# Spreading 1/den by DMA, and the projection by batch element, in a gated two-layer cross-attention kernel

## What was changed

The product that spreads 1/den is gone, and so are its matrix, the high and low parts of 1/den, and eight uses of banks 0 to 3. For each batch element the DMA queue of SyncE stores the 16 rows of 1/den in DRAM and loads them again, each row broadcast to 64 partitions, into one of two buffers `rb`; VectorE multiplies `qT` of that element by it (`a_norm`), and the projection goes by batch element, in two parts each. The rows of den are ordered so that the heads of one half lie together. In the list of steps the input load of the next group (`n_load`) is at the head of the pass, the turning of the next inputs (`n_turn`) before the last element's den, the V projection of element 0 after the first scores of both attentions, the V projections of attention 2 and their masked copies apart, and the turn of attention 2's context (`a_c3t`) after the projection. Some steps are named anew, so that each engine's part can stand at its own place.

```diff
@@ -119,7 +118,8 @@
         probs_all = sb("probs", [P, 4, 4, N])
         probs = probs_all[0:S]
         rden = a_f32[:, 0, :]
-        rden_hi, rden_lo = sb("rden_hi", [P, TOK], F32R), sb("rden_lo", [P, TOK], F32R)
+        rb = sb("rb", [P, 2, PAIRS, N])
+        rden_rows = [nc.dram_tensor(f"rden_rows{i}", [2, PAIRS, N], F32).ap() for i in range(2)]
 
         xs = sb("xs", [P, 4, GB, D])
         x1, x2, x3, x_out = (xs[:, i] for i in range(4))
...
@@ -199,20 +198,17 @@
         for i in range(PAIRS):
             use(("q", i), [2, 3, 0, 1][i % 4])
         for i in range(PAIRS):
-            if i == PAIRS - 3:
-                for j in range(2):
-                    use(("v", 0, j), j)
             use(("k", i), [2, 3, 0, 1, 0, 1, 2, 3][i])
         for b in range(GB):
             for c in range(4):
                 use(("s", b, c), c)
+            for j in range(2 if b == 0 else 0):
+                use(("v", 0, j), j)
             for i in range(2 if b + 1 < GB else 0):
                 use(("v", b + 1, i), i)
             for i in range(2):
                 use(("av", b, i), 2 + i)
             use(("den", b), 4)
-        for i in range(PAIRS):
-            use(("spread", i), i % 4)
         use("wo", 4)
         use("c3T", 3)
         use(("xT", 0), 4)
...
@@ -368,40 +364,48 @@
         def steps():
 
 
-            yield from [("a_xb",), ("a_q", 0)]
-            for i in range(4):
-                yield from [("a_q", 1 + i), ("b_g2", i)]
-            yield from [("a_q", 5), ("a_q", 6), ("b_down2",), ("a_q", 7)]
+            yield from [("a_xb",), ("n_load",), ("a_q", 0)]
+            yield from [("a_q", 1), ("a_q", 2), ("b_g2", 0), ("b_g2", 1), ("b_g2", 2), ("b_g2", 3)]
+            yield from [("a_q", 3), ("a_q", 4), ("b_down2",), ("a_q", 5), ("a_q", 6), ("a_q", 7)]
             for i in range(4):
                 yield ("a_k", i)
-            yield from [("b_ln3_stats",), ("b_ln3",), ("a_k", 4), ("b_k1",), ("a_v", 0), *[("b_v1", b) for b in range(GB)], ("b_turn3",), ("b_kmask",)]
-            yield from [("a_k", 5), ("a_k", 6), ("b_q1",), ("a_k", 7), ("b_scores", 0), ("b_shift", 0), ("b_exp", 0)]
+            yield from [("b_ln3_stats",), ("b_ln3",), ("a_k", 4), ("b_k1",), ("b_kmask",)]
+            for b in range(GB - 1):
+                yield from [("b_v1", b), ("b_vd", b)]
+            yield from [("a_k", 5), ("b_turn3",), ("a_k", 6), ("a_k", 7), ("b_q1",), ("b_v1", GB - 1)]
+            yield from [("b_scores", 0), ("b_shift", 0), ("b_vd", GB - 1), ("a_scores", 0)]
+            yield from [("a_exp", 0, 0), ("a_exp", 0, 1), ("a_exp", 0, 2), ("b_exp", 0), ("a_exp", 0, 3), ("a_v", 0), ("a_vc", 0)]
             for b in range(GB):
-                yield from [("a_scores", b), ("b_probs", b)]
+                if b > 0:
+                    yield from [("a_scores", b), *[("a_exp", b, c) for c in range(4)]]
+                yield from [("b_probs", b), ("a_clamp", b), ("b_sums", b)]
                 if b + 1 < GB:
-                    yield ("a_v", b + 1)
+                    yield from [("a_v", b + 1), ("a_vc", b + 1)]
+                else:
+                    yield ("n_turn",)
                 if b == 0:
                     yield ("a_late", 0)
-                yield from [("a_den", b), ("b_mix", b)]
+                yield ("a_den", b)
                 if b + 1 < GB:
                     yield from [("b_scores", b + 1), ("b_shift", b + 1)]
-                yield from [("a_av", b), ("a_rden", b)]
+                yield ("b_mix", b)
+                yield from [("a_rden", b), ("a_av", b)]
                 if b < 3:
                     yield [("n_norm_stats",), ("n_norm",), ("a_late_up2",)][b]
+                if b > 0:
+                    yield ("a_norm", b - 1)
                 if b + 1 < GB:
                     yield ("b_exp", b + 1)
             yield from end_steps()
 
         def end_steps():
-            yield from [("b_merge",), ("a_spread", 0), ("a_spread", 1), ("a_spread", 2), ("a_spread", 3), ("b_merge_turn",)]
-            yield from [("a_wo", 0), ("a_spread", 4), ("a_wo", 1), ("a_spread", 5), ("b_out1",), ("b_ln4_stats",), ("a_wo", 2)]
-            yield from [("a_spread", 6), ("b_ln4",), ("a_wo", 3), ("a_spread", 7), ("a_wo", 4), ("a_wo", 5), ("b_turn4",), ("a_wo", 6), ("a_wo", 7)]
-            yield ("b_gate",)
+            yield from [("b_merge",), ("a_wo", 0, 0), ("b_merge_turn",), ("a_wo", 0, 1), ("a_norm", 3), ("b_out1",), ("b_ln4_stats",)]
+            yield from [("a_wo", 1, 0), ("a_wo", 1, 1), ("a_wo", 2, 0), ("a_wo", 2, 1), ("b_ln4",), ("a_wo", 3, 0), ("a_wo", 3, 1), ("a_c3t",), ("b_turn4",), ("b_gate",)]
             for i, name in enumerate(up4_order):
                 if i == 2:
                     yield ("b_gate_turn",)
                 yield ("b_dT",) if name == "dT" else ("b_up4", name[1])
-            yield from [("a_x1",), ("b_bc", 0), ("b_bc", 1), ("n_turn",), ("a_late", 1), ("a_late", 2)]
+            yield from [("a_x1",), ("b_bc", 0), ("b_bc", 1), ("n_affine",), ("a_late", 1), ("a_late", 2)]
             yield from [("b_down4", EB + j) for j in range(SB)]
             for i in range(EB):
                 yield ("b_down4", i)
...
@@ -445,7 +450,7 @@
                     if t is not None and name in pieces and not (name in SETUP and groups["b"] is not None):
                         pieces[name](t, *more)
 
-            schedule([("n_norm_stats",), ("n_norm",), ("a_setup",), ("n_turn",), ("n_split",), ("a_weights",)], {"n": 0, "a": 0, "b": None})
+            schedule([("n_norm_stats",), ("n_norm",), ("a_setup",), ("n_turn",), ("n_affine",), ("n_split",), ("a_weights",)], {"n": 0, "a": 0, "b": None})
             schedule(steps(), {"n": 1, "a": 0, "b": None})
             for t in range(G - 1):
                 schedule(steps(), {"n": t + 2 if t + 2 < G else None, "a": t + 1, "b": t})
...
@@ -498,9 +503,8 @@
             sp.dma_start(b2col[0:M, :], f_b2.rearrange("(p a) -> p a", a=1)).then_inc(s_wout, 16)
             load_b(0)
 
-            def n_norm_stats(t):
-                if not (isinstance(t, int) and t == 0):
-                    load_a(t)
+            def n_load(t):
+                load_a(t)
 
             def a_c3(t):
                 if t + 1 < G:
...
@@ -510,8 +514,20 @@
                 wait_moved(sp, "down4", t)
                 sp.dma_start(out[bass.ds(t * GB, GB)].rearrange("b p d -> p b d"), x_out[:]).then_inc(sems["out_stored"], 16)
 
+            def a_rden(t, b):
+                wait_moved(sp, ("den", b), t)
+                wait(sp, f"rb{b % 2}_loaded", t, 32 * (b // 2))
+                for s in range(2):
+                    rows = slice(64 * s + 28, 64 * s + 28 + PAIRS)
+                    sp.dma_start(rden_rows[b % 2][s], rden[rows, b * N:(b + 1) * N]).then_inc(sems["rden_stored"], 16)
+                wait(sp, "rden_stored", t, 32 * (b + 1))
+                wait(sp, "av_normed", t, b - 1)
+                for s in range(2):
+                    sp.dma_start(rb[64 * s:64 * s + 64, b % 2], rden_rows[b % 2][s].partition_broadcast(64))\
+                        .then_inc(sems[f"rb{b % 2}_loaded"], 16)
+
             sp.sem_inc(sems["out_stored"], 16)
-            run(sp, {"n_norm_stats": n_norm_stats, "a_c3": a_c3, "b_out": b_out})
+            run(sp, {"n_load": n_load, "a_rden": a_rden, "a_c3": a_c3, "b_out": b_out})
             wait(sp, "out_stored", G - 1, 32)
 
         @block.gpsimd
...
@@ -747,16 +757,13 @@
                 cols_b = slice(b * N, (b + 1) * N)
                 wait_full(dve, ("den", b), t)
                 dve.reciprocal(rden[:, cols_b], bank(("den", b))[:, cols_b]).then_inc(moved_of(("den", b)), 1)
-                wait_moved(dve, ("den", b), t)
-                dve.tensor_copy(rden_hi[:, cols_b], rden[:, cols_b]).then_inc(sems["rden_hi_ready"], 1)
-                wait(dve, "rden_hi_ready", t, b + 1)
-                split(rden_lo[:, cols_b], rden[:, cols_b], rden_hi[:, cols_b]).then_inc(sems["rden_split"], 1)
-
-            def a_spread(t, i):
-                if i == 0:
-                    wait_all_moved(dve, [("av", GB - 1, 0), ("av", GB - 1, 1)], t)
-                wait_full(dve, ("spread", i), t)
-                dve.tensor_tensor(qT[:, i, :], bank(("spread", i)), qT[:, i, :], ALU.mult).then_inc(moved_of(("spread", i)), 1)
+
+            def a_norm(t, b):
+                wait(dve, f"rb{b % 2}_loaded", t, 32 * (b // 2 + 1))
+                wait_all_moved(dve, [("av", b, 0), ("av", b, 1)], t)
+                turned = qT[:, :, b * N:(b + 1) * N].rearrange("p (r q) n -> p q r n", q=2)
+                dve.tensor_tensor(turned, turned, rb[:, b % 2].rearrange("p (q r) n -> p q r n", q=2), ALU.mult)\
+                    .then_inc(sems["av_normed"], 1)
 
             def residual(dst, name, gate, add):
                 return dve.scalar_tensor_tensor(out=dst[:], in0=bank(name).rearrange("p (b d) -> p b d", b=GB),
...
@@ -1004,16 +1012,15 @@
                     wait_full(act, ("k", i), t)
```

(72 more changed lines are left out.)

4 lines of the change are left out of this document (removed).

## The computation

```python
# attention 1: 16 heads of 64, context of 120 rows
q = (lat @ Wq).reshape(b, n, H, D).transpose(0, 2, 1, 3)
k, v = jnp.split(ctx @ Wkv, 2, axis=-1)          # then by heads, as q
attn = jnp.clip(jnp.einsum('bhnd,bhsd->bhns', q, k) * scale, -11.0, 11.0)
attn = jax.nn.softmax(attn, axis=-1)
out = jnp.einsum('bhns,bhsd->bhnd', attn, v)
return out.transpose(0, 2, 1, 3).reshape(b, n, INNER) @ Wo + bo
# attention 2: 16 heads of 8, head h sees every STRIDE[h]-th row of the context
scores = jnp.einsum('btd,bsd->bts', Q[:, h], K[:, h, ::s, :]) * scale
attn = jax.nn.softmax(scores, axis=-1)
head_outs.append(jnp.einsum('bts,bsd->btd', attn, V[:, h, ::s, :]))
# the whole
x = x + tanh(g_xattn[0]) * attention1(layernorm(x), ctx)
x = x + tanh(g_ffn[0]) * ffn1(layernorm(x))
x = x + tanh(g_xattn[1]) * attention2(layernorm(x), ctx)
x = x + tanh(g_ffn[1]) * mixture_of_experts_ffn(layernorm(x))
```

## Where the time went without the edit

| what | before |
|---|---|
| time, median of 3 runs | 467.86 us (466.56 to 471.35) |
| the profiled execution's own time | 466.83 us |
| its span in the trace | 465.1 us |
| mean granted TensorE clock | 0.974 |
| TensorE matmul busy | 405.1 us (87%) |
| TensorE weight load busy | 313.5 us (67%) |
| VectorE busy | 287.4 us (62%) |
| ScalarE busy | 223.9 us (48%) |
| GpSimd busy | 82.4 us (18%) |
| DMA, bytes moved | 8.75 MB |
| longest wait of TensorE, at the start, for the first normalized input | 13.8 us |
| reciprocal of one element's den on VectorE (128x128) | 0.95 us |

### Its profile

One profiled execution on the slowest core, in us unless ns is written; L12 is line 12 of the kernel. 1 busy time (PEld: TensorE's weight loads), 2 busy tenths in 40 slices (PEclk: granted clock), 3 DMA queues, 4 the chain that ended last, 5 costly groups with the idle time before them and its releaser, 6 DMA issues. The chain is left out here.

```text
span 465.1 us, 8953 instructions
## 1 busy us (share of the span) xinstructions
PE 405.1 (87%) x3555; PEld 313.5 (67%) x3555; DVE 287.4 (62%) x903; ACT 223.9 (48%) x384; POOL 82.4 (18%) x151
## 2 busy tenths in 40 slices
PE   0689997998999999998999999998999999474596
PEld 0568886576778888576778877576879776243375
DVE  3747864374888666365887666456777563693443
ACT  3437615636556277254565277155763445244140
POOL 3871002340100123040100123040001031400100
PEclk9999998899999999999999999999999999989599
DMA  6711000200000000200000001000000000000000
GB/s 185 207 36 40 1 1 1 66 1 1 1 3 1 2 0 23 67 0 4 1 1 1 2 0 37 8 1 1 3 3 0 1 0 25 0 1 0 2 0 23
DMA packets 16704, 8.75 MB, mean 19 GB/s; under 512 B 4744, under 2 KB 16408, under 8 KB 16536
## 3 DMA queue, kind: packets, MB, share of 16 engines
q1 hardware_dynamic: 16664, 8.19, 6.4%
HBM read 7.14 MB, written 1.05 MB: 18 GB/s over the span
## 5 line engine op out<-in xcount | busy, mean ns | idle before, releaser
L604 POOL TENSOR_TENSOR b_rs<-b_mv,eps 128x4 f32<-128x4 f32 x12 | 2.4, 201 | 247.8 <-DVE b_mv L779 247.8
L1431 PE MATMUL ps<-down_w,hid 128*128 128x128 f32 x320 | 42.4, 281 | 0.3 <-ACT hid L1098 0.3
L1431 PEld LDWEIGHTS ps<-down_w,hid 128*128 128x128 f32 x320 | 38.1, 191 | 5.6 <-issue 4.1
L1021 ACT COPY qT<-ps 128x512 f32<-128x512 f32 x32 | 18.7, 585 | 40.8 <-PE ps L1235 40.8
L843 DVE TENSOR_REDUCE mx<-ps 128x4 f32<-128x480 f32 (+1 forms) x64 | 20.6, 387 | 28.6 <-PE ps L1340 28.5
L744 DVE TENSOR_SCALAR probs<-probs 120x512 f32<-120x512 f32 x64 | 25.9, 424 | 14.8 <-ACT probs L1015 12.4
L940 DVE TENSOR_TENSOR hid<-ps,hid 128x512 f32<-128x512 f32 x32 | 21.6, 686 | 19.8 <-PE ps L1423 19.8
L1015 ACT ACTIVATE probs<-ps 120x512 f32<-120x512 f32 x64 | 32.8, 597 | 1.9 <-PE ps L1208 1.9
L1235 PEld LDWEIGHTS ps<-probs,v 120*64 120x64 f32 x512 | 27.8, 137 | 6.7 <-issue 6.7
L1256 PE MATMUL ps<-wo_s,qT 128*128 128x128 f32 x256 | 32.3, 275 | 0.0
L1256 PEld LDWEIGHTS ps<-wo_s,qT 128*128 128x128 f32 x256 | 31.4, 191 | 1.2
(11 more groups left out here) (233 smaller groups left out, 958.9 us busy)
## 6 DMA issues: line engine op xcount, KB each, us to landing
c_in<-in_ctx_dram SPq DMA_DIRECT2D x8, 240.0 KB, 3.6
x_in<-in_x_dram SPq DMA_DIRECT2D x4, 256.0 KB, 2.9
kT<-in_L_xattn_Wkv_dram SPq DMA_DIRECT2D x1, 1024.0 KB, 7.6
hid<-in_L_ffn_w_dram SPq DMA_DIRECT2D x2, 512.0 KB, 5.2
out_dram<-xs SPq DMA_DIRECT2D x4, 256.0 KB, 2.3
kT<-in_L_xattn_Wq_dram SPq DMA_DIRECT2D x1, 512.0 KB, 5.6
wo_s<-in_L_xattn_Wo_dram SPq DMA_DIRECT2D x1, 512.0 KB, 6.7
hid<-in_L_ffn_sfc_dram SPq DMA_DIRECT2D x3, 128.0 KB, 4.2
```

The costliest lines, as they stand in the source:

```text
L1021: act.copy(qT[:, 4 * i:4 * i + 4, b * N:(b + 1) * N], bank(("av", b, i)).rearrange("p (a n) -> p a n", a=4))\
L1431: last = pe.matmul(bank("down4")[:, b * D:(b + 1) * D], hid[:, i, b * N:(b + 1) * N], down_w[:, i, :], start=(i == EB and b == 0), stop=(i ...
```

## Timing with the edit

Faster: a run takes 2.9% less time than it did.

The changed kernel takes 453.75 us (median of 4, 450.72 to 456.88) against 467.21 us of the kernel before: ratio 0.9706, 95% interval 0.9648 to 0.9765, so 13.5 us faster. Run again, beside the kernel before, it took 455.25 us against 467.04 us, ratio 0.9677 (0.9617 to 0.9737).

A forecast was written before the change was run, and what follows sets the result against it. TensorE was taken to set the pace at the end of each attention-1 group: 467.9 - 27.0 us of spread products + 6 us of new DMA waits = 447 us, range 438 to 458.

The forecast's parts named there:

- The moved V projection and scores should neither gain nor cost over 2 us.: Moved V projection and scores: at most 2 us gained or lost, since little wait is left there.
- What is taken away is 27.0 us.: End of each attention-1 group: TensorE loses 32 + 32 products spreading 1/den, 14.4 + 12.6 = 27.0 us in four groups.
- TensorE sets the pace: End of each attention-1 group: TensorE is the limit, busy 96.39 of 100 us around the last spread.
- VectorE's part: Per group, eight multiplies, a copy and a split become four multiplies of twice the size: about even, off the path.
- 6 us of new waits: DMA chain at each group's last element: 1 to 2 us new wait per group, more in the first, 6 us in all.
- the chain: Per batch element: reciprocal, store, 512 KB broadcast load, multiply; store and load 7.5 to 9.0 us, about 10 to 11 with VectorE steps.
- The way to the other side: Multiply's load wait in VectorE's queue delays clamps and layernorm, 2 us in 16 elements: 32 lost, 473 us; slower 0.06.

## Looking back

### Why the prediction was right or wrong

The prediction was 447 us (438 to 458); measured were 453.75 us. The direction and range held, but not for the reasons given: the removed products were worth far less than the 27.0 us forecast, the new order of the steps, put at nothing, brought 12.3 us, and a wait that the new projection order brings was not foreseen. That these errors offset each other was luck.

**The main cause.** The kernel is faster mainly because of the new order of its steps. With the order alone, the spread products kept and no DMA, it took 455.81 us against 468.14 us (ratio 0.9727); the whole change took 453.75 us against 467.21 us (0.9706), and 455.25 against 467.04 us (0.9677) when run again. What the DMA spread adds to it is 0.2 to 0.5% by these ratios, less than their intervals can tell from nothing. In one pass of the loop, at full clock, the order takes 3.75 of 102.75 us: 2.1 us of TensorE's waits, above all those for VectorE's clamps (2.2 to 0.2 us) and for ScalarE's probabilities of attention 2 (1.9 to 0.4 us), where now the V projection stands, and 1.4 us of its busy time. The traces give the DMA spread more than the times do. The three full passes were over (the last start of feed-forward 1's up projection) at 382.88 us before, at 372.61 us with the order alone, and at 365.04 and 366.55 us in two executions of the changed kernel: 10.3 us for the order and 6 to 8 us more for the rest. The time doesn't show most of this second part, since the changed kernel gave much of it back in the last stretch, which took 84.3 and 88.0 us at a mean clock of 0.86 and 0.81; the executions of the order alone at a mean clock of 0.970 to 0.974 leave 81 to 83 us for it (an estimate: their spans of 453.7 to 455.2 us less 372.61 us).

**"The moved V projection and scores should neither gain nor cost over 2 us."** This is the step that failed worst. I took 96% busy to mean that no wait was left. 4% of a pass are 4 to 5 us, and four passes of them are more than the 13.5 us that were gained. The waits view of one pass would have shown 1.9 us behind ScalarE's probabilities and 2.2 us behind the clamps.

**"What is taken away is 27.0 us."** The sum added up durations of matmuls that overlap. Their starts are 0.23 us apart; all 64 are worth 16.5 us, and TensorE's busy time fell by 16.0 us. The Trainium skill, TensorE: Matmul & The Clock Gate, section "Wait — 56ns, not 53.3ns?", puts the start-to-start time of back-to-back matmuls of 512 columns at 215.7 ns at the full clock. The trace has 0.23 us, 7% more, beside durations of 0.39 us.

**"TensorE sets the pace" at the end of a pass.** Only in part. With the products left out of the kernel before it took 468.29 us, ratio 1.0012: of the 4.1 us per pass 1.2 us showed at full clock, since VectorE's multiplies and the layernorm behind them set the end of the pass, and the clock took back the rest (at like mean clocks, 0.963 and 0.964, that kernel was 6 us faster than before, but its executions had the lower clocks). So VectorE's part was not off the path, as the prediction had it, nor even: its busy time fell by 12.3 us. In the new order the same products are worth more: from the order with them to the kernel with neither products nor DMA the time goes from 455.81 to 444.96 us, 10.9 us. That step holds the projection by batch element and the earlier turn of the inputs too; they were not taken apart. In the pass at full clock it took 3.8 us of TensorE's busy time away and added a wait of 1.40 us for the gate of the experts, as no part of the projection stands ahead of the gate any more. The prediction put that at nothing.

**"6 us of new waits" for the DMA.** The last element was its place, as forecast, and the chain was shorter than forecast (6.1 to 6.8 us from reciprocal to multiply, against 7.5 to 9.0 us). Its price is known only within bounds: with the DMA left out the changed kernel took 444.96 us, 9 to 10 us less by the medians, but 3 to 7 us less at like mean clocks. The traces show how it arises: VectorE waits 2.8 to 3.5 us for the last load of a pass and with it holds the residual and the layernorm, so that TensorE reaches the experts' gate 0.6 to 1.5 us later in each pass, 3.4 us in three passes; with stretches at half the clock the three passes are 4.1 us longer. The rest of the medians' difference stays open. If the passes of the other executions are like the traced ones, it lies in the last stretch, which has no store or load of 1/den at all, and whose clock differs from execution to execution.

**The way to the other side** was that VectorE's queue holds back the clamps. It is real, but behind another DMA: with only the load of the next inputs moved back to where it was, the changed kernel took 488.16 us. The load then stands behind the store and load of 1/den in SyncE's queue, VectorE waits 8 to 9 us for it in three passes, and TensorE with it. With the DMA spread and all of the old order it took 503.64 us. The prediction did not mention the early load; without it the change is 21 us slower than the kernel before.

### What to carry to other kernels

Price a removed matmul by the distance of starts in the timeline, never by the sum of its durations, and then ask which engine ends the stretch without it: here 16.5 us of products were worth 0 us in one order, where the clock fell too, and were part of 10.9 us in another. When an engine is 95% busy in a repeated stretch, list its waits in one repetition and multiply, since filling them can be worth more than removing work. When a queue gets a transfer that waits for a result of the pass, move every load that waits for nothing ahead of it (33 us here). When executions of a kernel differ in their mean clock, compare those of like clock besides the medians.

### What the hardware showed that I had not expected

- Two kernels that saved TensorE time also ran at a lower clock. The kernel before without the spread products, and the one with the products of feed-forward 1 side by side, each took 1.1 to 1.2 us less in a pass at full clock, and both had mean clocks of 0.96 to 0.98 in the passes around it where before had 0.98 and 1.00. Over all executions their mean clocks were 0.946 to 0.963 and 0.946 to 0.973, those of before 0.964 to 0.978, so both came out level with before (ratios 1.0012 and 1.0011). It is no rule: the changed kernel without DMA also has the products' work less, and its clock was 0.97, 1.00 and 1.00 in its three passes. What decided where the clock fell was not settled.
- In the last stretch TensorE ran at 1.2 GHz, half its clock, for most of 17 to 24 us, while it works in short bursts between waits. The busy times by stretch of two profiled executions of the changed kernel (stretch, its length, then busy TensorE, weight loads, VectorE, ScalarE, GpSimd, each with its count, the mean granted clock, the DMA share and GB/s):

```profile
406.40:423.40 17.00, 8.60 (x48) 6.17 (x45) 5.09 (x17) 4.21 (x7) 1.22 (x2) 0.57 0.00 1
```

```profile
405.00:428.90 23.90, 13.56 (x74) 10.13 (x75) 7.08 (x24) 6.41 (x12) 1.22 (x2) 0.55 0.00 1
```

  Four executions of the changed kernel took 450.72 and 451.28 us at mean clocks of 0.976 and 0.966, and 456.23 and 456.88 us at 0.951; the executions of before stayed between 0.964 and 0.978. So some of what the change saves elsewhere is lost in that stretch.
- A 512-column product of the fp32r kind (the high and low parts are of this type) that follows an fp32 one takes 0.32 to 0.34 us to the next start instead of 0.23 us: in the kernel before 187.93 to 188.26 us after a `w2blk` product, in the trace of the order alone 181.58 to 181.81 us after another of its kind. The old order changed kinds at each of four places.
- Two stores of 4 KB to DRAM, which the load behind them waits for, held it up for 1.6 us (issue to issue, 232.67 to 234.24 us, in the kernel with the input load moved back). The Trainium skill, DMA: Bandwidth & Descriptors, section "Anatomy of one DMA — SWDGE (gpsimd) path", ascribes most of a fixed cost of some 2 us to the confirmation that the last byte has landed; it describes another issuing engine. This queue's 1.6 us is of that size; no run here shows what it consists of.
